# Layernorm's small operations done for units of one to four tiles at once

**Profiler page.** The page is one execution under the profiler, slowest core; times in us unless marked ns, Lnnn a source line. Parts: engine busy times, 40 slices in busy tenths (PEclk is TensorE's granted clock), DMA queues, the critical chain, the costliest instruction groups (busy, mean ns, idle before and its releaser), DMA issues.

```text
span 479.1 us, 8817 instructions
## 1 busy us (share of the span) xinstructions
PE 416.2 (87%) x2315; PEld 335.9 (70%) x2315; DVE 361.9 (76%) x866; ACT 327.5 (68%) x643; POOL 249.3 (52%) x250
## 2 busy tenths in 40 slices
PE   2687999998889999889999989996698897869965
PEld 1475888786668877789998889995675564423334
DVE  5989799854377777777776677778889999956766
ACT  1376688788986666766776776774367777869535
POOL 2546566745564656545654456557677777400000
PEclk9988899999999999999999999999689999979989
DMA  8700000000000000000000000000000000000007
GB/s 272 289 1 0 1 0 0 0 0 1 1 0 0 0 2 1 0 0 1 1 1 0 0 2 1 1 2 0 1 1 1 1 0 1 0 0 1 0 37 314
DMA packets 3625, 11.20 MB, mean 23 GB/s; under 512 B 784, under 2 KB 1168, under 8 KB 3216
## 3 DMA queue, kind: packets, MB, share of 16 engines
q1 hardware_dynamic: 3600, 10.90, 6.0%
HBM read 6.71 MB, written 4.19 MB: 23 GB/s over the span
## 4 chain that ended last, share of the span: by engine, by line
DVE 31%; PE 25%; issue 19%; ACT 14%; POOL 7%; DMA 1%; DVEq 1%; ACTq 1%; POOLq 1%; SPq 0%
PE ps L895 7%; PE ps L897 6%; PE ps L896 6%; ACT gates L493 5%; DVE c L777 5%; DVE gates L752 4%; POOL gates L443 3%; DVE gates L773 3%; PE ps L889 3%; ACT gates L508 3%; DVE st L616 2%; DVE X L817 2%; DVE half L622 2%; DVE c L642 2%; DVE st L836 1%
## 5 line engine op out<-in xcount | busy, mean ns | idle before, releaser
L493 ACT ACTIVATE gates<-ps,lstm_bias 128x256 f32<-128x256 f32 (+2 forms) x312 | 159.4, 561 | 21.0 <-PE ps L897 17.9
L895 PE MATMUL ps<-h_hi,w_hi 128*128 (+3 forms) x264 | 88.0, 334 | 9.2 <-ACT gates L493 9.0
L895 PE MATMUL ps<-rec_hi,w_hi 128*128 (+3 forms) x240 | 81.7, 340 | 8.4 <-DVE rec_lo L713 8.4
L897 PE MATMUL ps<-h_hi,w_lo 128*128 (+3 forms) x264 | 84.2, 319 | 0.0
L896 PE MATMUL ps<-h_lo,w_hi 128*128 (+3 forms) x264 | 84.1, 319 | 0.0
L752 DVE TENSOR_TENSOR gates<-gates 128x336 f32<-128x336 f32 (+2 forms) x72 | 46.0, 638 | 47.9 <-ACT gates L508 47.9
L897 PE MATMUL ps<-rec_hi,w_lo 128*128 (+3 forms) x240 | 80.2, 334 | 0.0
L896 PE MATMUL ps<-rec_lo,w_hi 128*128 (+3 forms) x240 | 80.0, 333 | 0.0
L508 ACT ACTIVATE gates<-c 128x336 f32 (+5 forms) x72 | 35.2, 489 | 58.6 <-DVE c L777 52.2
L436 POOL TENSOR_TENSOR rec_lo<-gates,rec_hi 128x256 f32 (+5 forms) x48 | 49.6, 1034 | 42.2 <-DVE rec_hi L756 42.2
L895 PEld LDWEIGHTS ps<-h_hi,w_hi 128*128 128x128 f32 x264 | 50.9, 193 | 17.3 <-issue 11.5
(11 more groups left out here) (94 smaller groups left out, 779.6 us busy)
## 6 DMA issues: line engine op xcount, KB each, us to landing
out<-X SPq DMA_DIRECT2D x6, 512.0 KB, 2.7
X<-x SPq DMA_DIRECT2D x2, 1024.0 KB, 14.0
c<-lstm_w SPq DMA_DIRECT2D x1, 1792.0 KB, 10.3
X<-x SPq DMA_DIRECT2D x3, 512.0 KB, 7.8
out<-X SPq DMA_DIRECT2D x4, 256.0 KB, 2.0
X<-x SPq DMA_DIRECT2D x2, 256.0 KB, 3.8
graph_sb<-graph SPq DMA_DIRECT2D x1, 256.0 KB, 2.9
lin_sb<-lin_w SPq DMA_DIRECT2D x2, 128.0 KB, 13.1
```

Source lines behind the costliest of these rows:

```text
L493: nc.scalar.activation(dst, ps[:, k_bank, 0:n], func, bias=bias).then_inc(done, 1)
L895: nc.tensor.matmul(out_at, w_hi[:, m, w], hi, start=start, stop=False)
L897: return nc.tensor.matmul(out_at, w_lo[:, m, w], hi, start=False, stop=stop)
```

**Timings so far.**

| what | value |
|---|---|
| time, median of 3 runs | 480.16 us (479.71 to 480.79) |
| the profiled execution's own time | 481.05 us |
| its span in the profile | 479.1 us |
| mean granted TensorE clock | 0.959 |
| busy: PE (TensorE matmul) | 416.2 us, 87% |
| busy: DVE (VectorE) | 361.9 us, 76% |
| busy: ACT (ScalarE) | 327.5 us, 68% |
| busy: POOL (GpSimd) | 249.3 us, 52% |
| DVE busy in 10 to 20 us, 350 to 390 us, 390 to 410 us | 9.58 of 10, 37.09 of 40, 19.10 of 20 us |

**Reference program.**

```
h = maximum(layernorm(x), 0)                       # over the last axis, eps 1e-5
h = relu(adj @ (h @ Wg0 + bg0)); h = relu(adj @ (h @ Wg1 + bg1))
for p in 1..4:                                     # windows of p rows, one LSTM of p steps for each
    last = lstm_last(Wih[p-1], Whh[p-1], b, windows(h, p))
    h[:, p-1::p, :] = last                         # the last row of each window is replaced
x = x + h
h = maximum(layernorm(x), 0)
h = batchnorm(relu(batchnorm((A_hat @ h) @ W1.T + b1)) @ W2.T + b2)   # A_hat: normalised adj + I
x = x + h
```

**Modification.** The tiles are put together in units: first stage [0], [1], [2, 3], and then three units of four; closing stage eight units of two. bn_stats is still done for each tile; the seven VectorE operations and the two GpSimd operations are done once for a unit, on up to 128x16 numbers. In the first stage the bn_stats run up to two tiles further ahead. `rstd` and `shift` have two buffers, used in turn by the units. In the closing loop the variance of a unit, tiles n-2 and n-1, is computed in slot n for even n. The loops of VectorE and GpSimd in the first stage, and of VectorE, GpSimd and ScalarE in the closing stage, are written out instead of being run as loops. The diff, without blank lines and the declaration of one semaphore:

```diff
--- before.py
+++ after.py
@@ -111,6 +111,17 @@
     k, g0, dg = body[job.q]
     back = min(NUMBER[k, g] - NUMBER[k - 1, g] for g in (g0 + dg * i for i in range(1, n)))
     return job.number - back + 1
+LN_UNITS = [[0], [1], [2, 3], [4, 5, 6, 7], [8, 9, 10, 11], [12, 13, 14, 15]]
+LN_FIRST = len(LN_UNITS)
+LN_UNITS += [[NT + t, NT + t + 1] for t in range(0, NT, 2)]
+LN_MOST = 4 * TB
+HALVES = {0: [2, 3], 1: [4, 5], 2: [6, 7]} | {t - 5: [t] for t in range(8, NT)}
+UNIT_SLOTS = {0: 2, 2: 3, 6: 4, 10: 5}
+UNIT_OF = {t: (n, TB * unit.index(t)) for n, unit in enumerate(LN_UNITS) for t in unit}
 def at_least(engine, sem, value):
@@ -174,15 +185,17 @@
         lstm_bias = sb("lstm_bias", [P, SKIPS * 4])
         vec1_sb = sb("vec1_sb", [P, 3, H1])
         vec2_sb = sb("vec2_sb", [P, 3, 1])
-        mhalf = sb("mhalf", [P, TB])
+        mhalf = sb("mhalf", [P, 1])
         deg3 = sb("deg3", [P, 4])
         dinv = sb("dinv", [P, 1])
-        st = sb("st", [P, TB, 6])
-        half = sb("half", [P, 5, TB])
-        var_eps = sb("var_eps", [P, TB])
-        neg_mean = sb("neg_mean", [P, TB])
-        rstd = sb("rstd", [P, TB])
-        shift = sb("shift", [P, TB])
+        st_of, half_of = ([gates[:, q, I_, a:b].rearrange(f"p (k r) -> p {order}", k=k) for q in range(2)]
+                          for a, b, k, order in ((0, 6 * LN_MOST, 6, "r k"), (6 * LN_MOST, 9 * LN_MOST, 3, "k r")))
+        var_eps = sb("var_eps", [P, LN_MOST])
+        neg_mean = sb("neg_mean", [P, LN_MOST])
+        rstd = sb("rstd", [P, 2, LN_MOST])
+        shift = sb("shift", [P, 2, LN_MOST])
         st1 = sb("st1", [P, H1, NT, 6])
         st2 = sb("st2", [P, NT, 6])
@@ -322,7 +336,12 @@
             return job.number - 1 if isinstance(job.g, int) and job.g == 2 else job.number
-        def closing_loop(early, tile, engine, n_stages):
+        def rows_of(values, t, b):
+            n, at = UNIT_OF[t]
+            return values[:, n % 2, at + b:at + b + 1]
+        def closing_loop(early, tile, engine, n_stages, unrolled=False):
@@ -332,11 +351,12 @@
                 for u in range(2):
                     n = 2 * i - 4 + u
                     tile(n, u, 0, min(n, n_stages - 1) if isinstance(n, int) else n_stages - 1, last_job(i))
-            peeled = 2 + (n_stages + 1) // 2
+            peeled = NG if unrolled else 2 + (n_stages + 1) // 2
             for i in range(2, peeled):
                 iteration(i)
-            with engine.Fori(peeled, NG) as i:
-                iteration(i)
+            if not unrolled:
+                with engine.Fori(peeled, NG) as i:
+                    iteration(i)
             for n in range(2 * NG - 4, NT + n_stages - 1):
                 tile(n, n % 2, max(0, n - NT + 1), n_stages - 1, None)
@@ -379,25 +399,29 @@
                                     pattern=[[-1, P]], channel_multiplier=1).then_inc(ident_ready, 1)
             pool.wait_ge(mhalf_ready, 1)
-            def layernorm_rstd(n, used):
+            def layernorm_rstd(n):
+                at = slice(0, TB * len(LN_UNITS[n]))
                 pool.wait_ge(ln_stats, n + 1)
-                at_least(pool, used, n)
-                nc.gpsimd.tensor_tensor(rstd[:], var_eps[:], mhalf[:], ALU.pow).then_inc(rstd_done, 1)
+                if n >= 2:
+                    used = LN_UNITS[n - 2][-1]
+                    pool.wait_ge(xn_ready if used < NT else f_ready, used + 1)
+                nc.gpsimd.tensor_tensor(rstd[:, n % 2, at], var_eps[:, at], mhalf[:].to_broadcast([P, TB * len(LN_UNITS[n])]), ALU.pow).then_inc(rstd_done, 1)
                 pool.wait_ge(rstd_done, n + 1)
-                nc.gpsimd.tensor_tensor(shift[:], neg_mean[:], rstd[:], ALU.mult).then_inc(ln_ready, 1)
+                nc.gpsimd.tensor_tensor(shift[:, n % 2, at], neg_mean[:, at], rstd[:, n % 2, at], ALU.mult
+                                        ).then_inc(ln_ready, 1)
             def weights_lo(m):
                 pool.wait_ge(w_hi_ready, m + 1)
                 nc.gpsimd.tensor_tensor(w_lo[:, m, :], w_raw[:, m, :], w_hi[:, m, :].bitcast(f32),
                                         ALU.subtract).then_inc(w_ready, 1)
-            layernorm_rstd(0, xn_ready)
+            layernorm_rstd(0)
+            layernorm_rstd(1)
             def convolutions(i, first, last):
-                if first == 0 and not (isinstance(i, int) and i + 1 >= NT):
-                    layernorm_rstd(i + 1, xn_ready)
+                if i in UNIT_SLOTS:
+                    layernorm_rstd(UNIT_SLOTS[i])
                 if isinstance(i, int) and i == 2:
                     pool.wait_ge(deg_ready, 1)
                     nc.gpsimd.tensor_tensor(dinv[:], deg3[:, 3:4], mhalf[:, 0:1], ALU.pow).then_inc(dinv_ready, 1)
@@ -415,12 +439,8 @@
                 if isinstance(i, int) and 2 <= i <= 5:
                     for m in range(2 * i - 4, min(2 * i - 2, 7)):
                         weights_lo(m)
-            for i in range(6):
-                convolutions(i, 0, i)
-            with pool.Fori(6, NT - 1) as i:
-                convolutions(i, 0, 5)
-            for i in range(NT - 1, NT + 5):
-                convolutions(i, max(0, i - NT + 1), 5)
+            for i in range(NT + 5):
+                convolutions(i, max(0, i - NT + 1), min(i, 5))
             def low_part(job):
@@ -463,10 +483,10 @@
                     low_part(prev)
                 if job and u == 1:
                     low_part(job)
-                if first <= 1 <= last:
-                    layernorm_rstd(NT + n - 1, f_ready)
+                if u == 0 and 2 <= n <= NT:
+                    layernorm_rstd(LN_FIRST + n // 2 - 1)
             gather(0, 0)
-            closing_loop(input_gate, rstd_and_gather, pool, 2)
+            closing_loop(input_gate, rstd_and_gather, pool, 2, unrolled=True)
             for j in range(H1 + 1):
                 pool.wait_ge(bn_var, j + 1)
@@ -480,13 +500,13 @@
                     act.wait_ge(lstm_loaded, 32)
                 nc.scalar.activation(w_hi[:, m, :], w_raw[:, m, :], ACT.Copy).then_inc(w_hi_ready, 1)
-            def normalise(rows, n):
-                act.wait_ge(ln_ready, n + 1)
-                act.wait_ge(agg_done, n)
+            def normalise(rows, t):
+                act.wait_ge(ln_ready, UNIT_OF[t][0] + 1)
+                act.wait_ge(agg_done, t)
                 for b in range(TB):
                     a = nc.scalar.activation(f_in[:, b:b + 1, :], rows[:, :, b * P:(b + 1) * P], ACT.Relu,
-                                             bias=shift[:, b:b + 1], scale=rstd[:, b:b + 1])
+                                             bias=rows_of(shift, t, b), scale=rows_of(rstd, t, b))
                 a.then_inc(f_ready, 1)
             def gate(k_bank, dst, func, bias, n, done):
@@ -580,7 +600,7 @@
                     tanh_cell(job)
                 if first <= 2 <= last:
                     normalise(X[:, ds(n - 2, 1), :], NT + n - 2)
-            closing_loop(lambda job: lstm_gates(job, last_buffers(job)), aggregate, act, 6)
+            closing_loop(lambda job: lstm_gates(job, last_buffers(job)), aggregate, act, 6, unrolled=True)
             def relu_y(t, k):
                 nc.scalar.activation(y[:, k, ds(t, 1), :], y[:, k, ds(t, 1), :], ACT.Relu,
@@ -608,54 +628,48 @@
         @block.vector
         def _(dve):
-            LN = 4
             def halves(t):
                 for b in range(TB):
-                    a = nc.vector.bn_stats(st[:, b, :], X[:, ds(t, 1), b * P:(b + 1) * P])
-                a.then_inc(ln_steps, 1)
+                    a = nc.vector.bn_stats(st_of[t // NT][:, UNIT_OF[t][1] + b, :], X[:, t % NT, b * P:(b + 1) * P])
+                a.then_inc(tile_stats, 1)
             def variance(n):
-                dve.wait_ge(ln_steps, LN * n + 1)
-                nc.vector.tensor_tensor(half[:, 0, :], st[:, :, 1], st[:, :, 4], ALU.add)
-                nc.vector.tensor_tensor(half[:, 1, :], st[:, :, 1], st[:, :, 4], ALU.subtract)
-                nc.vector.tensor_tensor(half[:, 2, :], st[:, :, 2], st[:, :, 5], ALU.add).then_inc(ln_steps, 1)
-                dve.wait_ge(ln_steps, LN * n + 2)
-                nc.vector.scalar_tensor_tensor(half[:, 3, :], half[:, 1, :], 0.25, half[:, 1, :], ALU.mult, ALU.mult)
-                nc.vector.tensor_scalar(half[:, 4, :], half[:, 2, :], 1.0 / P, EPS, ALU.mult, ALU.add
+                at = slice(0, TB * len(LN_UNITS[n]))
+                st, half = st_of[n >= LN_FIRST], half_of[n >= LN_FIRST]
+                dve.wait_ge(tile_stats, LN_UNITS[n][-1] + 1)
+                nc.vector.tensor_tensor(half[:, 0, at], st[:, at, 1], st[:, at, 4], ALU.add)
+                nc.vector.tensor_tensor(half[:, 1, at], st[:, at, 1], st[:, at, 4], ALU.subtract)
+                nc.vector.tensor_tensor(half[:, 2, at], st[:, at, 2], st[:, at, 5], ALU.add).then_inc(ln_steps, 1)
+                dve.wait_ge(ln_steps, 3 * n + 1)
```

(48 more changed lines are left out.)

**Forecast.** It took VectorE, then ScalarE, to bound the first stage and a ring of waits through scaling, TensorE, gates and cell the closing loop. Sum: 480.2 - 2 + 8.5 - 1 = 485.7, say 485.5 us; range 474 to 492 us.

**Effect.** The kernel now needs 3.7% more time.

The changed kernel took 498.14 us (median of 4 runs, 497.87 to 499.33), against 479.94 us for the kernel before beside it: ratio 1.0374, 95% interval 1.0351 to 1.0397. It is slower by 18 us; the forecast was 485.5 us, with 474 to 492 as its range. The span of the profiled execution grew from 479.1 to 496.3 us, by 17.2 us.

What follows compares the result with a forecast made beforehand.

Steps and rivals of the forecast that it cites:

- the delay of five pairs: Closing loop: later scaling of even tiles, less the slack, lengthens five pairs by some 8.5 us in all.
- the tail behind them: Closing stage after the last LSTM job: put down as zero extra time, because VectorE is freed.
- The scaling of even tiles waits: Closing loop: ScalarE's scaling of even tiles must wait for a variance that was ready before; start about 2.5 us later.
- The scaling starts 2.5 us later: Closing loop, tile n-2: scaling moves from 391.17 to near 393.7 us, behind variance, power and product.
- 1.3 to 2.3 us for each pair: Closing loop: what the 2.5 us later scaling adds to each of five pairs after slack, some 8.5 us together.
- the slack: Closing loop: spare time from last gate's end (363.33) to cell's start (364.56), 1.2 us; less in later pairs.
- the ring and VectorE are about even: After the last job: the closed chain of waits and VectorE's work set about the same pace; zero extra time.
- the last unit costs zero: End of closing stage: the last unit's first tile waits for its second, yet adds zero because VectorE is freed.
- First stage minus 2 us: First stage, VectorE setting the pace until about 30 us: fewer small operations but earlier bn_stats, a gain of 2 us.
- written-out loops minus 1 us: Loops written out instead of run as loops: a return of about 1 us.
- The way to the other side: Closing loop: VectorE alone sets the pace, each pair shortens by over 1 us, giving 473 us; chance of faster 0.3.

**Why the prediction had the right sign and less than half the size.**

The main cause of the measured outcome: in the closing loop, the statistics of a pair of tiles are computed in the slot in which the first of the two is already to be scaled. ScalarE waits 3.02 us for them in the pair at 385 us (2.99 to 3.09 us in each of the five pairs), ahead of a scaling that lies on the ring of all engines (addition to X, variance, power, scaling, aggregation, the next LSTM job's products and gates, cell, next addition), and that ring now sets the period. Moving the variance, the power and the product one slot earlier, and nothing else, took the kernel from 498.1 to 479.7 us. Part of the loss is the clock: TensorE, left idle by that wait, went on at half its clock, and extra matmuls in the wait took the kernel to 490.4 us.

Two terms of the forecast's sum failed: the delay of five pairs, from tile 2 to tile 12, put at 8.5 us, measured 13.0 us, above all because it left out TensorE's clock; and the tail behind them, put at nothing, measured 6.1 us. In the profiles the forecast's sum is -3 + 8.5 + 0 = 5.5 us, and the measured one -1.9 us (up to the addition of tile 2) + 13.0 + 6.1 = 17.2 us.

Point by point:

- "The scaling of even tiles waits for a variance that until now was ready, and lies on a ring." Right. The chain of waits of the changed kernel runs X addition, variance, power, scaling, aggregation, job, cell, X addition. The same kernel with the statistics one slot earlier, at 479.7 us, shows it by experiment.
- "The scaling starts 2.5 us later." Too small. Measured from the addition to X it moved from 0.53 to 3.62 us, by 3.1 us. The term used the power at its old width of four columns, 1.04 us; at eight columns it took 1.63 us. Giving the even tile its own four columns first brought the kernel to 490.2 us.
- "1.3 to 2.3 us for each of five pairs, some 8.5 us." This term was too small. The five intervals between tiles 2 and 12 grew by 2.1, 2.8, 2.6, 3.9 and 1.6 us, 13.0 us together. The sum left out what an idle TensorE does to its own clock: at 386.6 to 390.0 us it was busy for 0.07 us, and from 390.0 to 396.1 us the granted clock was 0.50. With the wait filled by ten matmuls the clock behind it stayed at 1.00, a pair took 12.7 us instead of 13.6 to 15.5 us, and the five intervals were together 4.6 us longer than before instead of 13.0 us: the other 8.4 us went with the clock. The Trainium skill, page Perfetto Trace Analysis, section Matmul Optimizations, says that the matmul engine scales its power with utilization. No trace shows the power; of the clock these numbers bear it out.
- "1.3 to 2.3 us for each pair", as the price of the delay without the clock, came near by luck. With the wait filled, the four intervals that go through a job grew by 1.1 to 1.2 us, and the fifth, which goes through none, by nothing. The delay was 3.1 us and not 2.5 us, and the slack 1.9 us and not 1.2 us: the forecast took the last gate's end, but the cell starts behind the third of four gates (end 362.62, cell 364.56). Two errors of 0.6 and 0.7 us cancelled.
- "After the last job the ring and VectorE are about even; the last unit costs zero." Wrong, by 6.1 us, the largest miss of the sum: 2.0 us in the pair behind the last job and 4.1 us from tile 14 to the end. I had seen VectorE busy for 19.10 of 20 us there and set its relief against the wait. But the ring in the tail also has the late statistics in it, ScalarE idles 2.15 us for them at 414.17 us. With the statistics one slot earlier the two stretches took 3.0 and 3.6 us less. TensorE's clock was lower too (0.82 from 404 to 432 us; 1.00 before). With the wait filled and the clock at 1.00, the pair behind the last job got 1.6 us shorter, but tile 14 to the end only 0.5 us; whether the extra matmuls stood in the way there was not tried.
- "First stage minus 2 us, written-out loops minus 1 us." Their sum is near, but no run shows either term alone. With the closing loop in units of one tile, the kernel took 477.1 us, 3.3 us under the kernel before by the ratio; that holds the double buffers of `rstd` and `shift` too, which the forecast did not count. The first addition to X came only 0.85 us earlier in the changed kernel's profile and 0.5 us earlier in that of the kernel with units of one, so most of the gain does not come from the first stage: there GpSimd's 6.52 us wait for the statistics of four tiles and the power of 16 columns, 2.93 us, stood in front of other GpSimd work that VectorE needed.
- The way to the other side, "VectorE alone sets the closing loop, and the freed operations shorten each pair by over 1 us", did not happen. VectorE, busy for 37.09 of 40 us there before, was now idle for 4.69 us ahead of one cell. Where the statistics were in time, units of two still did not beat units of one (479.7 against 477.1 us).

The sum by what was measured: 480 us, minus 3.3 us for the rest of the change, plus 21.0 us for the late units of two (498.1 - 477.1), of which 18.4 us went when only the slot was moved. The kernel with the filled wait and the one with the power in two parts took 7.7 and 7.9 us off, and both gained partly by a higher clock, so their gains are not to be added. The Trainium skill, the same page, section Optimizing Scalar/DVE Operations, says of ScalarE and VectorE that grouping operations can improve throughput if the engine is saturated, and that breaking instructions up may help when they cause bubbles on other engines. For the first no run here shows a gain: units of two in time took 479.7 us, units of one 477.1 us. The second held on GpSimd, of which that section does not speak: with the power in two parts the kernel took 490.2 us instead of 498.1 us.

**What to carry to other kernels.**

Batching delays the first member until the last one is there: before putting small operations into units, find the consumer of the first member and check in which slot it comes, not only how many instructions go away. Price the batch at its new width; on GpSimd a power of 4, 8 and 16 columns took 1.0, 1.6 and 2.9 us, and everything queued behind it waits. A new wait ahead of TensorE can cost more than its length, since the work behind it may run at half the clock, so add that to the sum or place the wait where TensorE has other work. And read the slack of a ring from the operation that the next one really waits for.

**What the runs showed of the hardware that I had not expected.**

- The power on GpSimd costs by the column: 1.04 us for 128x4, 1.64 us for 128x8, 2.93 us for the first 128x16 (3.18 us in the mean of three), so by estimate a fixed part of some 0.4 us and 0.16 us for each column. VectorE's small operations took 0.15 to 0.18 us at 4, at 8 and at 16 columns in most places. Batching took 23.5 us of busy time off VectorE in this kernel and 10 us off GpSimd.
- Ten extra 128x128 matmuls for each of the odd tiles made the kernel 7.7 us shorter. The only gain that the trace shows is the clock behind the wait, 1.00 instead of 0.50. In the kernel before, pairs with a granted clock of 0.70 and 0.85 took as long (11.5 and 11.6 us) as those at 1.00.
- With units of one tile the closing loop has as many operations as before, and yet a pair took 11.0 us instead of 11.5 to 11.6 us once the loops were written out and rstd had two buffers. Which of the two did it was not tried.
